# Gated mix of a transformer layer: four hidden banks, grouped products and gates, residual add one step later

## The chip, the cores and the metric

The kernel runs on one core of a Trainium2 chip. The metric is the device time of one execution in microseconds (us), lower is better. The engines are named as in the profile: PE multiplies matrices, DVE, ACT and POOL work on vectors, SP issues transfers. Each engine runs its own instructions in order and waits for others by semaphores; a semaphore named `x_ready` counts up when an x is ready, one named `x_taken` when its buffer is free again.

## What is computed

The whole kernel computes four pre-norm layers (attention-like block and feed-forward block each) on 4096 tokens of 128 features, in float32. The change touches the last part of the first block: four branches (a short filter, a long filter, a delta-rule output and the direct values) are mixed per token and head, with weights from a small gate network that sees the normed hidden state and four statistics of each branch.

```python
NH, DV, FLOOR = 4, 32, 0.05
def _stats(x):
    mean = jnp.mean(x, -1, keepdims=True)
    var = jnp.var(x, -1, keepdims=True)
    am = jnp.mean(jnp.abs(x), -1, keepdims=True)
    l2 = jnp.linalg.norm(x, axis=-1, keepdims=True)
    return jnp.concatenate([mean, var, am, l2], -1)
...
stats_vec = jnp.concatenate([_stats(local_short), _stats(local_long), _stats(delta_out), _stats(v_direct)], -1)
hs_exp = jnp.broadcast_to(hidden_states[:, :, None, :], (B, L, NH, HID))
gate_in = jnp.concatenate([hs_exp, stats_vec], -1)
h1 = jax.nn.gelu(gate_in @ mlp_w1 + mlp_b1, approximate=False)
logits = h1 @ mlp_w2 + mlp_b2
probs = jax.nn.softmax(logits / jnp.exp(log_temp), -1)
probs = FLOOR + (1.0 - 4.0 * FLOOR) * probs
o = probs[..., 0:1] * local_short + probs[..., 1:2] * local_long + probs[..., 2:3] * delta_out + probs[..., 3:4] * v_direct
o = o * jax.lax.rsqrt(jnp.mean(o * o, -1, keepdims=True) + EPS) * o_norm_w
return o.reshape(B, L, NH * DV) @ Wo
```

The result is added to the residual stream.

## The kernel before

The residual stream `xT` and the normed one `xnT` stay on the chip for the whole kernel as [128 features, 4096 tokens]; the stages follow one another, each closed by a barrier of all engines. The stage `gated_mix` (tiles named `l0g_...`) goes over the tokens in 8 sequences of 512 columns, b = 0 to 7. It is a software pipeline: in step `at`, every engine runs a list of functions written out by hand, for different sequences. Sequence b has its statistics made in step b, its gate network run in step b + 1, its weights and mix in step b + 2, and its norm, output product and residual add in step b + 3. There are 11 steps, `at` from 0 to 10. The order of the calls in the loops over `at` is the order of the work on each engine, and no engine overtakes itself.

In one full step, in order:

- DVE: `means` (L846, L848), `mean_square` (L853), `absolutes` (L857), `normed` (L861 to L867), `logits` (L871 to L875), `variances` (L881 to L884), `weights` (L888 to L895), `weigh` (L899 to L902), `add_half` (L908), `finish` (L918, the residual add, which reads the output product in `ps_y`), `turn_stats` (L914, which transposes the statistics `st` into `stF` for PE).
- ACT: `square_out` (L753), `take_logits` (L758), `absolutes` (L763), `root` (L769), `exponent` (L773), `squares` (L778, L782), `norm_out` (L787), `hidden` (L794, the four Gelus, one for each head), `norms` (L798, the square root that completes the statistics of the current sequence). Between functions of different kinds it loads tables (ACT_TABLE_LOAD).
- POOL: `center` (four subtractions, L826, after L848) and its part of the mix (`weigh`, L832, L834, after L895).
- PE: for each of four heads a hidden product in two parts, the shared input part (L718, weight `w1a`) and the statistics part, with 32 rows of contraction for each head (L721, weight `w1b`); for each head a gate product (L729) that fills 32 of 128 output partitions of `ps_l`; and the output product (L734). A float32 product shows as two passes in the trace.

PE's results lie in PSUM, in banks of 512 float32 columns. `ps_h` has two banks, so the head number n = 4b + h uses bank n % 2, and the input part of head n waits until the Gelu of head n - 2 has read that bank. `h1`, the Gelus' output, has two buffers as well. PE's loop body is

```python
if live(at - 1):
    hidden(at - 1, 0)
    hidden(at - 1, 1)
if live(at - 3):
    output(at - 3)
if live(at - 1):
    for h in range(H):
        gate(at - 1, h)
        if h + 2 < H:
            hidden(at - 1, h + 2)
```

so that the gate of head 0 stands behind the output product, and the hidden product of head 2 behind the gate of head 0.

Of the kernel before, what the change touches and what calls it, by code (L numbers as in the profile page):

```python
# [133 lines left out]
def l0_attn(nc, xT, xnT, c, t):  # L134
# [10 lines left out]
    with ExitStack() as outer:  # L145
        ph = Phase(nc, outer, "l0a")
        k, v = ph.sb("k", [P, TOK]), ph.sb("v", [P, TOK])
        heads, tri = ph.sb("heads", [P, L0_H]), ph.sb("tri", [P, 3, L0_C])
        loaded = ph.sem("loaded")
        with nc.Block() as block:  # L150
            @block.sync
            def _(sp):
                sp.dma_start(heads[:], t["heads4"]).then_inc(loaded, 16)
                sp.dma_start(tri[:], t["tri32"]).then_inc(loaded, 16)
                sp.wait_ge(loaded, 16 * 2)
        clear(nc, ph.sems)
        with ExitStack() as inner:
            ph = Phase(nc, inner, "l0d")
            q, att, tt = (ph.sb(n, [P, TOK]) for n in ("q", "att", "tt"))
            beta = ph.sb("beta", [P, NSEQ * L0_N])  # L160
            delta_inputs(nc, xnT, t, q, k, v, att, tt, beta, heads, tri)
            short, long = ph.sb("short", [P, TOK]), ph.sb("long", [P, TOK])
            delta_inverse(nc, tt, t, v, short, long)
            delta_chunks(nc, q, k, v, att, tt, beta, heads, tri)
            delta_scan(nc, q, k, att, tt, heads)
            gated_mix(nc, xT, xnT, t, (short, long, k, v))

# [490 lines left out]

def gated_mix(nc, xT, xnT, t, branches):

# [3 lines left out]
    with ExitStack() as ctx:  # L664
        ph = Phase(nc, ctx, "l0g")
        w1a, w1b, w2, wo = ph.sb("w1a", [P, P]), ph.sb("w1b", [P, P]), ph.sb("w2", [P, C]), ph.sb("wo", [P, P])
        b1, b2, temp, onorm, eps = (ph.sb(n, [P, 1]) for n in ("b1", "b2", "temp", "onorm", "eps"))
        xc, sq, ab = (ph.sb(n, [P, 4, SEQ]) for n in ("xc", "sq", "ab"))
        sums, sumc, msq, sumsq = (ph.sb(n, [P, 4, N]) for n in ("sums", "sumc", "msq", "sumsq"))
        st, stF = ph.sb("st", [P, 2, N, C]), ph.sb("stf", [P, 2, SEQ])  # L670
        h1 = ph.sb("h1", [P, 2, SEQ])
        lg, lgK = ph.sb("lg", [P, SEQ]), ph.sb("lgk", [P, N, C])
# [4 lines left out]
        osq, oT, oF = ph.sb("osq", [P, SEQ]), ph.sb("ot", [P, SEQ]), ph.sb("of", [P, SEQ])  # L677
        ps_h, ps_l, ps_y = (ph.ps(n, [P, 2, SEQ]) for n in ("psh", "psl", "psy"))
        (loaded, temp_ready, mean_ready, centered, absed, abs_taken, squared, sq_taken, msq_ready, sumsq_ready, norm_ready, st_ready, h_ready, h1_ready,
# [25 lines left out]
        live = lambda b: 0 <= b < NSEQ  # L705
        STEPS = NSEQ + 3
        stat = lambda b, s: st[:, b % 2, :, 0:16].rearrange("p n (x s) -> p x s n", s=4)[:, :, s, :]
# [6 lines left out]
        def _(pe):  # L714
            def hidden(b, h):
                n = b * H + h
                at_least(pe, h1_ready, n - 1)
                pe.matmul(ps_h[:, n % 2, :], w1a[:], cols(xnT, b), start=True, stop=False)  # L718
                if h == 0:
                    pe.wait_ge(st_ready, b + 1)  # L720
                pe.matmul(ps_h[:, n % 2, :], w1b[h * C:(h + 1) * C, :], stF[h * C:(h + 1) * C, b % 2, :], start=False, stop=True,  # L721
                          tile_position=(h * C, 0)).then_inc(h_ready, 1)

            def gate(b, h):
                n = b * H + h
                pe.wait_ge(h1_ready, n + 1)
                if h == 0:
                    at_least(pe, lg_ready, b - 1)
                pe.matmul(ps_l[h * C:(h + 1) * C, b % 2, :], w2[:], h1[:, n % 2, :], start=True, stop=True).then_inc(l_done, 1)  # L729

# [5 lines left out]
            for at in range(STEPS):  # L736
                if live(at - 1):
                    hidden(at - 1, 0)
                    hidden(at - 1, 1)
                if live(at - 3):  # L740
                    output(at - 3)
                if live(at - 1):
                    for h in range(H):
                        gate(at - 1, h)
                        if h + 2 < H:
                            hidden(at - 1, h + 2)

        @block.scalar
        def _(act):
# [5 lines left out]
            def take_logits(b):  # L755
                act.wait_ge(l_done, H * (b + 1))
                at_least(act, lg_taken, b)
# [31 lines left out]
            def hidden(b):  # L789
                for h in range(H):  # L790
                    n = b * H + h
                    act.wait_ge(h_ready, n + 1)
                    at_least(act, l_done, n - 1)
                    act.activation(h1[:, n % 2, :], ps_h[:, n % 2, :], ACT.Gelu, bias=b1[:]).then_inc(h1_ready, 1)  # L794

# [47 lines left out]
        def _(dve):  # L843
# [76 lines left out]
            for at in range(STEPS):  # L920
                if live(at):
                    means(at)
                if live(at - 3):
                    mean_square(at - 3)
# [8 lines left out]
                if live(at - 2):  # L933
                    weights(at - 2)
                    weigh(at - 2)
                    add_half(at - 2)
                if live(at - 3):
                    finish(at - 3)
                if live(at):
# [1696 lines left out]
```

## Time and profile before

| what | us |
|---|---|
| median of 3 timed runs | 3734.8 |
| lowest, highest of them | 3731.42, 3751.38 |
| the profiled execution, its own time | 3729.7 |
| span of the profiled execution, first to last instruction | 3727.9 |
| the stage `gated_mix`, from its first transfers to its last instruction | 453 to 676 of the span |

Over the whole span PE is busy for 2864.9 us (77%), DVE for 2064.9 (55%), ACT for 1811.3 (49%) and POOL for 1140.0 (31%). These are means over many stages with different limits; the stage in question is 6% of the span. So it is read by itself: the busy time of its steps, its table of waits, and the order in time within a step. In the order in time, a number in brackets is how long the engine had been idle before the instruction, and behind the arrow stands what ended that.

### The profile page before, as it was taken

To read this page: it belongs to the slowest core of one execution; us is meant where nothing else is said; L and a number is where in the kernel's file an instruction comes from. 1 tells how busy PE (TensorE), PEld (TensorE's weight loads), DVE (VectorE), ACT (ScalarE), POOL (GpSimd) and SP (SyncE) were. 2 spreads that over 40 slices of the span, in tenths; PEclk is the share of its full clock that TensorE was granted. 3 is DMA by queue.
4 is the path that set the end of the run, shared out by engine and by line. 5 is a ranking of instruction groups with operands and counts; after the bars stand their busy time and mean duration, and the time that the engine had idled before them with its cause. 6 is when DMAs were issued, how large, how long until landed. Compare 5 with 4: busy or idle time off the path is not lost. (4 is left out here: it accounts for less than half of the span.)

```text
span 3727.9 us, 48528 instructions
## 1 busy us (share of the span) xinstructions
PE 2864.9 (77%) x15668; PEld 1356.7 (36%) x15668; DVE 2064.9 (55%) x3806; ACT 1811.3 (49%) x3830; POOL 1140.0 (31%) x1089
## 2 busy tenths in 40 slices
PE   6888866548888688867888766649997698886787
PEld 3588711212222344432444422434443122222433
DVE  3664367346773566633666523545555488863577
ACT  5617455415555566652666643322223067776222
POOL 0150323033432588810888600150000423300000
PEclk8988968757888899978999988869999589998799
DMA  1051000022220000000000000000000222200000
GB/s 37 23 85 13 3 0 0 5 55 53 53 54 2 20 1 1 2 7 19 1 1 1 1 7 5 1 27 1 0 0 10 51 53 53 48 7 1 22 0 23
DMA packets 87307, 69.65 MB, mean 19 GB/s; under 512 B 42936, under 2 KB 80592, under 8 KB 86832
## 3 DMA queue, kind: packets, MB, share of 16 engines
q1 hardware_dynamic: 87088, 66.93, 8.6%
q8 instruction: 113, 1.85, 0.2%
q14 instruction: 106, 0.87, 0.1%
HBM read 47.51 MB, written 19.40 MB: 18 GB/s over the span
## 5 line engine op out<-in xcount | busy, mean ns | idle before, releaser
L1277 DVE TENSOR_REDUCE l3a_mx<-l3a_psa 128x1 f32<-128x512 f32 x512 | 320.6, 685 | 107.0 <-PE l3a_psa L1126 103.4
L1216 ACT ACTIVATE l3a_pt<-l3a_pss 128x512 f32<-128x512 f32 x512 | 270.8, 602 | 93.3 <-PE l3a_pss L1136 89.9
L1274 DVE CUSTOM_DVE_ANT_0 l1a_psa<-l1a_psa,l1a_maskw 128x384 f32<-128x384 f32 (+3 forms) x512 | 239.1, 521 | 133.1 <-PE l1a_psa L1126 130.7
L2143 PE MATMUL l1l_psm<-l1l_w,l1l_h 128*128 128x512 f32 x512 | 260.8, 634 | 35.9 <-POOLq L2360 33.7
L1216 ACT ACTIVATE l1a_pt<-l1a_pss 128x256 f32<-128x256 f32 (+3 forms) x512 | 190.1, 449 | 156.8 <-PE l1a_pss L1136 154.2
L2245 ACT ACTIVATE l1l_p<-l1l_pss,l1l_bias,l1l_rn 128x128 f32<-128x128 f32 x512 | 228.0, 454 | 34.4 <-DVE l1l_bias L2314 16.9
L1711 ACT ACTIVATE l2fx_sg<-l2fx_psa 128x512 f32<-128x512 f32 (+1 forms) x136 | 81.3, 598 | 241.4 <-PE l2fx_psa L1656 241.4
L2367 POOL TENSOR_TENSOR l1l_rn<-l1l_ss,l1l_half 128x16 f32<-128x16 f32 x64 | 187.2, 2925 | 10.0 <-issue 9.4
L2379 POOL TENSOR_TENSOR l1l_turnable<-l1l_prod 128x256 f32<-128x256 f32 x256 | 180.4, 726 | 30.8 <-issue 30.5
L2294 DVE TENSOR_REDUCE l1l_ss<-l1l_sq 128x8 f32<-128x512 f32 x128 | 87.5, 686 | 156.4 <-ACT l1l_sq L2228 156.0
L1126 PE MATMUL l3a_psa<-l3a_kst,l3a_qst 48*128 48x512 bf16 x512 | 145.6, 425 | 26.2 <-DMA l3a_kst<-l3a_scratch 19.4
L2304 DVE TENSOR_TENSOR l1l_prod<-l1l_psm,l1l_tables 128x1024 f32<-128x1024 f32 x128 | 156.7, 1224 | 15.8 <-issue 12.7
L1126 PE MATMUL l1a_psa<-l1a_kst,l1a_qst 48*128 48x384 bf16 (+3 forms) x512 | 129.4, 367 | 35.8 <-DMA l1a_kst<-l1a_scratch 25.0
L1311 POOL TENSOR_SCALAR_AFFINE_SELECT l1a_pt<-l1a_pt 128x512 f32<-128x512 f32 x128 | 81.5, 637 | 233.3 <-ACT l1a_pt L1216 230.9
L1758 DVE TENSOR_TENSOR l2fx_lt<-l2fx_sg,l2fx_psb 128x512 f32<-128x512 f32 x128 | 88.0, 687 | 113.4 <-PE l2fx_psb L1656 107.3
L1136 PE MATMUL l3a_pss<-l3a_qst,l3a_kst 50*128 50x512 bf16 x512 | 126.1, 395 | 25.7 <-ACT l3a_pt L1216 23.6
L1151 PE MATMUL l3a_pso<-l3a_pt,l3a_v 128*32 128x512 f32 x1024 | 139.4, 619 | 0.0
L1136 PE MATMUL l1a_pss<-l1a_qst,l1a_kst 50*128 50x256 bf16 (+3 forms) x512 | 114.0, 342 | 30.8 <-ACT l1a_pt L1216 23.7
L1678 PE MATMUL l2fx_pso<-l2fx_gated,l2f_wo 128*128 128x512 f32 x256 | 132.2, 597 | 2.6 <-DVE l2fx_gated L1765 2.6
L2391 POOL TENSOR_TENSOR l1l_p<-l1l_p,l1l_r 128x1024 f32<-128x1024 f32 x64 | 121.4, 1897 | 41.4 <-DVE l1l_r L2319 30.8
L2143 PEld LDWEIGHTS l1l_psm<-l1l_w,l1l_h 128*128 128x128 f32 x512 | 89.0, 193 | 120.9 <-issue 75.8
L2234 ACT COPY l1l_v<-l1l_psm 128x512 f32<-128x512 f32 x128 | 75.2, 587 | 101.1 <-PE l1l_psm L2143 92.0
(531 smaller groups left out, 6443.7 us busy)
## 6 DMA issues: line engine op xcount, KB each, us to landing
l1a_scratch<-l1a_parts SPq DMA_DIRECT2D x8, 768.0 KB, 3.5
l1a_qst<-l1a_scratch SPq DMA_DIRECT2D x96, 64.0 KB
l1a_kst<-l1a_scratch SPq DMA_DIRECT2D x96, 64.0 KB
l3a_scratch<-l3a_parts SPq DMA_DIRECT2D x8, 768.0 KB, 3.4
l3a_qst<-l3a_scratch SPq DMA_DIRECT2D x96, 64.0 KB
l3a_kst<-l3a_scratch SPq DMA_DIRECT2D x96, 64.0 KB
l0t_w<-in_L_attn_toeplitz SPq DMA_DIRECT2D x32, 80.0 KB, 2.1
l_a_scratch<-l0d_tt SPq DMA_DIRECT2D x1, 2048.0 KB, 6.3
```

Of the source, the lines that this page charges most:

```text
L1126: pe.matmul(ps_a[:, (n * G + g) % RING, 0:width(qt)], qst[rows, s % NSTACK, i, qt * P:(qt + 1) * P], kst[rows, s % NSTACK, i, 0:width(qt)] ...
L1136: pe.matmul(ps_s[:, (n * G + g) % RING, q_from(kt):SEQ], kst[rows, s % NSTACK, i, kt * P:(kt + 1) * P], qst[rows, s % NSTACK, i, q_from(kt ...
L1151: mm = pe.matmul(ps_o[32 * g:32 * (g + 1), q_from(kt):SEQ], v[:, s % 2, kt, half * G + g, e, :, :].rearrange("p a d -> p (a d)"), pt[:, n ...
L1216: act.activation(pt[:, n % NPT, g, q_from(kt):SEQ], ps_s[:, (n * G + g) % RING, q_from(kt):SEQ], ACT.Exp, scale=SCALE).then_inc(exped, 1)
L1274: dve.tensor_tensor_reduce(ps_a[:, (n * G + g) % RING, 0:wd], ps_a[:, (n * G + g) % RING, 0:wd], maskw[:, SEQ - wd:], 1.0, -3e38, ALU.add, ...
L1277: dve.tensor_reduce(of, ps_a[:, (n * G + g) % RING, 0:wd], AX.X, ALU.max).then_inc(a_taken, 1)
L1678: pe.matmul(ps_o[:, r, :], O, gated[0:m, n % NBUF, :], start=(u == 0), stop=(u == NU - 1 and not more)).then_inc(out_done, 1)
L2143: mm = pe.matmul(ps, h[:, b % 2, first:first + P], w[:, part * INNER:(part + 1) * INNER], start=True, stop=True)
L2245: act.activation(p[:, n % 2, e, i, :], ps_s[:, e, i, :], ACT.Exp, bias=bias[:, n % 2, e, i:i + 1], scale=rn[:, n % 4, 2 * i + e:2 * i + e ...
L2304: dve.tensor_tensor(prod[:, which].rearrange("p a (h d) -> p a h d", d=D), ps.unsqueeze(1).to_broadcast([P, 2, H, D]), tables[:, qt, which ...
L2367: pool.tensor_tensor(rn[:, n % 4], ss[:, n % 4], half[:], ALU.pow).then_inc(rn_ready, 1)
L2379: tt = pool.tensor_tensor(out[:, :, u, :], straight[:, :, u, :], crossed[:, :, 1 - u, :], ALU.add)
```

## The change

- `ps_h` gets four banks and `h1` four buffers, one for each head. The functions `hidden` and `gate` of PE become `hidden_inputs` (the input parts of four heads), `hidden_stats` (their statistics parts) and `gates` (the four gate products, after all four Gelus, with one increment of `l_done` at the end).
- PE's step is now: `hidden_stats` and `gates` of sequence at - 1, `output` of at - 3, `hidden_inputs` of sequence `at`, for use in the next step. The output product thus comes after the gates.
- DVE's `finish` moves from before `turn_stats` to the next step, between `means` and `mean_square`; there are 12 steps instead of 11.
- ACT's order of functions stays; `take_logits` waits for one increment per sequence, and the Gelus for the gates of the sequence before.
- The three work buffers `xc`, `sq`, `ab` no longer have memory of their own: they lie over `q`, `att` and `tt` of the stages before, which nothing reads any more.

The diff, without the change of the loop counts and of the call's arguments in the caller:

```diff
@@ -665,17 +665,18 @@
-        xc, sq, ab = (ph.sb(n, [P, 4, SEQ]) for n in ("xc", "sq", "ab"))
+        xc, sq, ab = (x[:, 0:4 * SEQ].rearrange("p (x s) -> p x s", x=4) for x in spare)
...
-        h1 = ph.sb("h1", [P, 2, SEQ])
+        h1 = ph.sb("h1", [P, H, SEQ])
...
-        ps_h, ps_l, ps_y = (ph.ps(n, [P, 2, SEQ]) for n in ("psh", "psl", "psy"))
+        ps_h = ph.ps("psh", [P, H, SEQ])
+        ps_l, ps_y = (ph.ps(n, [P, 2, SEQ]) for n in ("psl", "psy"))
...
-        STEPS = NSEQ + 3
+        STEPS = NSEQ + 4
@@ -712,21 +713,23 @@
 
         @block.tensor
         def _(pe):
-            def hidden(b, h):
-                n = b * H + h
-                at_least(pe, h1_ready, n - 1)
-                pe.matmul(ps_h[:, n % 2, :], w1a[:], cols(xnT, b), start=True, stop=False)
-                if h == 0:
-                    pe.wait_ge(st_ready, b + 1)
-                pe.matmul(ps_h[:, n % 2, :], w1b[h * C:(h + 1) * C, :], stF[h * C:(h + 1) * C, b % 2, :], start=False, stop=True,
-                          tile_position=(h * C, 0)).then_inc(h_ready, 1)
-
-            def gate(b, h):
-                n = b * H + h
-                pe.wait_ge(h1_ready, n + 1)
-                if h == 0:
-                    at_least(pe, lg_ready, b - 1)
-                pe.matmul(ps_l[h * C:(h + 1) * C, b % 2, :], w2[:], h1[:, n % 2, :], start=True, stop=True).then_inc(l_done, 1)
+            def hidden_inputs(b):
+                for h in range(H):
+                    at_least(pe, h1_ready, H * (b - 1) + h + 1)
+                    pe.matmul(ps_h[:, h, :], w1a[:], cols(xnT, b), start=True, stop=False, skip_group_check=True)
+
+            def hidden_stats(b):
+                pe.wait_ge(st_ready, b + 1)
+                for h in range(H):
+                    pe.matmul(ps_h[:, h, :], w1b[h * C:(h + 1) * C, :], stF[h * C:(h + 1) * C, b % 2, :], start=False, stop=True,
+                              tile_position=(h * C, 0), skip_group_check=True).then_inc(h_ready, 1)
+
+            def gates(b):
+                pe.wait_ge(h1_ready, H * (b + 1))
+                at_least(pe, lg_ready, b - 1)
+                for h in range(H):
+                    mm = pe.matmul(ps_l[h * C:(h + 1) * C, b % 2, :], w2[:], h1[:, h, :], start=True, stop=True, tile_position=(0, h * C))
+                mm.then_inc(l_done, 1)
 
             def output(b):
                 pe.wait_ge(o_ready, b + 1)
@@ -735,15 +738,12 @@
 
             for at in range(STEPS):
                 if live(at - 1):
-                    hidden(at - 1, 0)
-                    hidden(at - 1, 1)
+                    hidden_stats(at - 1)
+                    gates(at - 1)
                 if live(at - 3):
                     output(at - 3)
-                if live(at - 1):
-                    for h in range(H):
-                        gate(at - 1, h)
-                        if h + 2 < H:
-                            hidden(at - 1, h + 2)
+                if live(at):
+                    hidden_inputs(at)
 
         @block.scalar
         def _(act):
@@ -753,7 +753,7 @@
                 act.activation(osq[:], mix[:, b % 2, :], ACT.Square).then_inc(mix_squared, 1)
 
             def take_logits(b):
-                act.wait_ge(l_done, H * (b + 1))
+                act.wait_ge(l_done, b + 1)
                 at_least(act, lg_taken, b)
                 act.activation(lg[:], ps_l[:, b % 2, :], ACT.Identity, scale=temp[:], bias=b2[:]).then_inc(lg_ready, 1)
 
@@ -788,10 +788,9 @@
 
             def hidden(b):
                 for h in range(H):
-                    n = b * H + h
-                    act.wait_ge(h_ready, n + 1)
-                    at_least(act, l_done, n - 1)
-                    act.activation(h1[:, n % 2, :], ps_h[:, n % 2, :], ACT.Gelu, bias=b1[:]).then_inc(h1_ready, 1)
+                    act.wait_ge(h_ready, H * b + h + 1)
+                    at_least(act, l_done, b)
+                    act.activation(h1[:, h, :], ps_h[:, h, :], ACT.Gelu, bias=b1[:]).then_inc(h1_ready, 1)
 
             def norms(b):
                 act.wait_ge(sumsq_ready, b + 1)
@@ -920,6 +919,8 @@
             for at in range(STEPS):
                 if live(at):
                     means(at)
+                if live(at - 4):
+                    finish(at - 4)
                 if live(at - 3):
                     mean_square(at - 3)
                 if live(at):
@@ -934,8 +935,6 @@
                     weights(at - 2)
                     weigh(at - 2)
                     add_half(at - 2)
-                if live(at - 3):
-                    finish(at - 3)
                 if live(at):
                     turn_stats(at)
```

## Rows read from the trace of the kernel before

**Rows 1.** Step 5: length; PE, PEld, DVE, ACT, POOL busy us (instructions); clock; DMA

```profile
566.70:590.80 24.10, 15.40 (x27) 3.60 (x26) 18.16 (x27) 13.52 (x23) 8.70 (x7) 0.79 0.00 1
```

**Rows 2.** Waits of the stage: who waited for whom; us, times, longest

```profile
ACT l0g_h L794 <- PE l0g_psh L721: 53.9, 16, 5.4
DVE l0g_stf L914 <- ACT l0g_st L798: 28.5, 8, 9.4
DVE l0g_sumc L881 <- ACT l0g_sq L782: 21.2, 8, 2.8
```

**Rows 3.** Order in time, end of step 5: start us, us, engine, line, [idle before]

```profile
580.23 1.27 ACT L794 ACTIVATE l0g_h<-l0g_psh,l0g_b 128x512 f32<-128x512 f32 x2
...
585.18 0.69 ACT L794 ACTIVATE l0g_h<-l0g_psh,l0g_b 128x512 f32<-128x512 f32 x1 [3.69 <-PE l0g_psh L721]
...
587.03 0.69 DVE L908 TENSOR_TENSOR l0g_mix<-l0g_mix,l0g_half 128x512 f32<-128x512 f32 x1
...
587.63 0.68 DVE L918 TENSOR_TENSOR main_xT<-main_xT,l0g_psy 128x512 f32<-128x512 f32 x1
...
588.26 0.69 ACT L794 ACTIVATE l0g_h<-l0g_psh,l0g_b 128x512 f32<-128x512 f32 x1 [2.39 <-PE l0g_psh L721]
...
590.43 0.61 ACT L753 ACTIVATE l0g_osq<-l0g_mix 128x512 f32<-128x512 f32 x1
590.68 0.71 DVE L914 STREAM_TRANSPOSE l0g_stf<-l0g_st 128x512 f32<-128x512 f32 x1 [2.36 <-ACT l0g_st L798]
...
593.17 0.62 ACT L763 ACTIVATE l0g_ab<-l0a_v 128x512 f32<-128x512 f32 x1
```

**Rows 4.** Order in time, steps 1 and 2 of the stage

```profile
480.42 1.27 ACT L794 ACTIVATE l0g_h<-l0g_psh,l0g_b 128x512 f32<-128x512 f32 x2
...
491.28 0.71 DVE L914 STREAM_TRANSPOSE l0g_stf<-l0g_st 128x512 f32<-128x512 f32 x1 [9.40 <-ACT l0g_st L798]
...
494.52 2.28 DVE L857 TENSOR_REDUCE l0g_st<-l0g_ab 128x64 f32<-128x2048 f32 x1
...
517.82 0.71 DVE L914 STREAM_TRANSPOSE l0g_stf<-l0g_st 128x512 f32<-128x512 f32 x1 [6.87 <-ACT l0g_st L798]
```

**Rows 5.** Order in time, PE at the lower clock level

```profile
507.44 2.07 PE L721 MATMUL l0g_psh<-l0g_stf,l0g_w1b 32*128 32x512 f32 x2
...
509.44 1.92 PE L729 MATMUL l0g_psl<-l0g_h,l0g_w 128*32 128x512 f32 x2
...
578.97 2.08 PE L734 MATMUL l0g_psy<-l0g_of,l0g_wo 128*128 128x512 f32 x2 [8.36 <-ACT l0g_of L787]
```

**Rows 6.** Order in time, PE in the l3a stage: four column tiles

```profile
3101.33 1.07 PE L1151 MATMUL l3a_pso<-l3a_pt,l3a_v 128*32 128x512 f32 x8
```

**Rows 7.** One line's instructions, L2304: duration ns min/median/max, first and last start

```profile
L2304 DVE TENSOR_TENSOR l1l_prod<-l1l_psm,l1l_tables x128: 1211/1225/1226, 1249.9 to 2112.1; 128x1024 f32<-128x1024 f32 x128
```

**Rows 8.** Order in time, DVE beside POOL in step 5

```profile
572.97 0.77 DVE L864 TENSOR_TENSOR l0g_mix<-l0g_mix,l0g_rms 128x512 f32<-128x512 f32 x1
...
573.15 1.52 POOL L826 TENSOR_TENSOR l0g_xc<-l0a_v,l0g_st 128x512 f32<-128x512 f32 x1
...
582.17 1.07 POOL L832 TENSOR_TENSOR l0g_half<-l0a_k,l0g_pr 128x512 f32<-128x512 f32 x1 [7.50 <-DVEq L895]
582.19 1.61 DVE L899 TENSOR_TENSOR l0g_mix<-l0d_short,l0g_pr 128x512 f32<-128x512 f32 x1
```

**Rows 9.** Order in time, end of step 8 and step 9

```profile
645.48 1.27 ACT L794 ACTIVATE l0g_h<-l0g_psh,l0g_b 128x512 f32<-128x512 f32 x2
...
649.66 0.69 DVE L908 TENSOR_TENSOR l0g_mix<-l0g_mix,l0g_half 128x512 f32<-128x512 f32 x1
...
653.95 0.62 ACT L753 ACTIVATE l0g_osq<-l0g_mix 128x512 f32<-128x512 f32 x1
...
655.19 0.78 ACT L758 ACTIVATE l0g_lg<-l0g_psl,l0g_b,l0g_temp 128x512 f32<-128x512 f32 x1 [0.62 <-PE l0g_psl L729]
...
657.28 0.31 ACT L769 ACTIVATE l0g_rms<-l0g_ms,l0g_eps 128x16 f32<-128x16 f32 x1
```

More of the change, by code:

```diff
@@ L165, in l0_attn @@
             delta_scan(nc, q, k, att, tt, heads)
-            gated_mix(nc, xT, xnT, t, (short, long, k, v))
+            gated_mix(nc, xT, xnT, t, (short, long, k, v), (q, att, tt))
 L0_H, L0_C = 4, 32
@@ L655, in _, with gated_mix @@
                 dve.tensor_tensor(at(o, n), at(o, n), of_all(ps_o, n), ALU.add).then_inc(o_taken, 1)
-def gated_mix(nc, xT, xnT, t, branches):
+def gated_mix(nc, xT, xnT, t, branches, spare):
     H, C, N = L0_H, L0_C, L0_N
```

## The prediction, made before the changed kernel was run

> **What bounds the kernel now.** The change lies in one stage of a one-core kernel whose stages follow each other behind barriers, so the stage is read alone: 459 us to 676 us of the span. I first read the busy time by stretches of one pipeline step [rows 1]. A step takes 24.1 us; DVE is busy for 18.2 of it, PE for 15.4, ACT for 13.5, POOL for 8.7. No engine is full, so a loop of waits sets the step. Next, the table of waits for the stage [rows 2]: the largest rows belong to engines with time to spare (ACT waits 53.9 us in total for the hidden products of PE). What counts is the waiting of DVE, the fullest engine, and it has two large rows: 28.5 us before L914 (the transpose of the statistics), for ACT's L798, and 21.2 us before L881, for ACT's squares.
>
> Then the order in time of one step [rows 3]. ACT issues two Gelus, stands still for 3.7 us until PE delivers the third head, then 2.4 us for the fourth, loads a table, takes the square root of L798, and only then DVE, done with L918 since 588.31, may start L914 at 590.68. The stalls come from two hidden banks: a head's products can't begin until an older head has been read, and gate and hidden products alternate on PE. So the loop is DVE's work in the step, plus ACT's late L798.
>
> **The change part by part.** I count from the profiled execution: 3729.7 us, span 3727.9 us and 1.8 us around it.
>
> (a) *Four banks.* For `hidden` on ACT all four heads are ready beforehand, and the four Gelus run without a gap. Two take 1.27 us, the second starting some 0.58 us after the first (1.27 less the 0.69 of one), so four take 1.27 + 2 x 0.58 = 2.43 us: from 580.23 to 582.66 instead of 588.95 [rows 3]. From the end of the last Gelu to L914's start the trace has 590.68 - 588.95 = 1.73 us (table load, L798, semaphore), so L914 could start at 584.4. But DVE's own work, L908, ends at 587.72. DVE is late next, and L914 starts there, behind a drain of about 0.07 us. So in a full step the whole wait goes, and no more: ACT being earlier still buys nothing.
>
> Over the stage: 28.5 us in 8 waits [rows 2]. The first, in step 0, has no Gelus before it and stays (28.5 less the other seven, about 0.3). In step 1 DVE has little to do: Gelus from 480.42 to 482.85, L914 at 484.58 instead of 491.28 [rows 4]; 6.7 of its 9.4 us go and 2.7 stay. The six others, 28.5 - 0.3 - 9.4 = 18.8 us together (6.87 in step 2 [rows 4], 2.36 in step 5 [rows 3]), go but for the drain. Sum: 28.5 - 0.3 - 2.7 - 6 x 0.07 = **25.1 us**.
>
> (b) *Is PE in time?* From the end of the Gelus PE now does four gates, `output`, four input products, and after L914 four statistics products. Four gates at once: the only rows with four 32-column products back to back are L1151's, whose eight passes took 1.07 us [rows 6], as long as one product alone; at the lower level a lone gate takes 1.92 us [rows 5]. So gates 1.9 to 2.0, `output` 2.1, inputs 8.0, statistics between 2.1 (side by side) and 8.0 (one by one): 20.1 us at most, while the fourth Gelu of the next step is due about 22.2 - 0.7 = 21.5 us after. The 22.2 is the new step: 24.06 less the wait of 2.3, plus the 0.44 of (d). It fits even if the clock never rises; in the step of [rows 1] 0.79 of it was granted. For statistics with 32 rows each I know no row; the Trainium skill (TensorE: Matmul & The Clock Gate, Part 3: Packing small matmuls) measured 3.07x for four such tiles, which as an estimate makes 8.0 us into 2.6; the sum is the same by both.
>
> (c) *`take_logits` now needs four gates that start only after the last Gelu.* In a full step ACT reaches it about 0.6 us after L908 ends, some 5.6 us after the Gelus; the gates take 2. Hidden. In step 2 there is no such cover: ACT comes to it at 484.5, the gates end at 484.9, the absolutes, queued behind it on ACT, end near 487.8, and DVE's L857 is due at 494.52 - 6.7 = 487.8 [rows 4]. Cost between 0 and 5.0 us (gates one by one at the lower level, 489.95); I take 0, by the row of L1151.
>
> (d) *`finish`, one DVE add of 0.68 us (0.60 from start to start [rows 3]) with one semaphore increment, moves past `turn_stats` and `means`*; steps 4 to 8 have it, now of an older sequence, before `mean_square`, `normed` and all behind them, step 3 has none, so its sum over the stage is nil. It waits for `output`, which PE moved behind the gates: ready some 4 us after the Gelus, needed 8.4 after (L914 at 587.79, `means` and its scaling 3.2). Nothing there. Beside it POOL now runs `center`. An add with one operand in PSUM isn't slowed by POOL: L2304 keeps within 1211 to 1226 ns over 128 instances in a stage in which POOL is the busy engine [rows 7]. But L864 slides 0.60 us later against POOL. Now it starts at 572.97, ahead of POOL's fourth subtraction, which takes 1.52 us where POOL's L832, on the same shape, takes 1.07 [rows 8]. Then it would start at 573.57, after POOL's start at 573.15, and I price it by L899, which starts with POOL's L832 and ends 0.56 us after that has ended [rows 8]: 573.15 + 1.07 + 0.56 = 574.78 instead of 573.74 + 0.60 = 574.34. **Loss 0.44 us** in each of steps 4 to 7, 1.8 us; ends 0 (it isn't slowed) and 3.4 us (as much as L899, 1.61 - 0.77 each).
> The Trainium skill (SBUF — State Buffer, Who interferes with whom) says the same of both: a VectorE instruction with two SBUF inputs and a GpSimd one that reads SBUF exclude each other, one with a single SBUF input is free. By it the loss is these 1.8 us, by L864's own row alone (0.77 us while POOL ran) it would be nil.
>
> (e) *The drain.* In step 9 nothing but the chain counts. Now ACT is in the Gelus of sequence 7 until its square of the mix, L753, at 653.95, and the root starts at 657.28 [rows 9]: 3.33 us, of which 0.62 is a wait for gates. Then the Gelus end at 645.48 + 2.43 = 647.91, L908 at 650.35, the square starts at 650.4, and 2.7 us later, at 653.1, ACT is ready for the root. DVE's `finish` stands ahead of `mean_square` and waits for gates (647.9 to 649.9) and `output` (to 651.9), ends at 652.6; `mean_square` ends 653.2, the root starts at 653.25. **Gain 4.0 us**; ends 4.2 (higher clock) and -1.1 (gates one by one at the lower level: `finish` ends at 657.7). The added twelfth step holds only the last `finish`, which was last before too: nil.
>
> (f) Work buffers laid over q, att and tt: same instructions on same shapes, behind a barrier; nil. One l_done increment for four: nil.
>
> **Sum:** 25.1 - 1.8 + 4.0 = 27.3 us, 3702.4 us against 3729.7. The three timed runs have a median of 3734.8, 5.1 above the profiled execution, the lowest 1.7 above it; with the profiled one the four centre on 3733.1, and I forecast the time of such runs: **3706 us**, 0.7% less.
>
> **Rivals.** *Gates one after another, clock rising as before.* Against it stand L1151's rows; for it, that L1151 runs in a stage with a busier PE. Gates take 5.9 us (two at 1.9, two at 1.05). In full steps that is still covered. In step 2 they cost 3.9 us, in the drain 3.0 of the 4.0. Saving 20 us: 3713 us.
>
> *PE becomes the bound: slower.* Gates one by one and the lower level throughout: 8.0 + 2.1 + 8.0 + 8.0 = 26.1 us from Gelus to the last statistics, plus 0.7 for its Gelu: a step of 26.8 instead of 24.1, +13.5 us over steps 3 to 7, against 6.7 us of step 1 and about 2 of step 2, nothing in the drain: 5 us slower, 3738 us. It decides from 21.5 us of PE work on. For it: PE's work is gathered into one burst with about ten idle microseconds before it, and after 8.4 us of idling L734 runs at the lower level [rows 5]. Against it: the 1.07 us of [rows 6], and 0.79 granted [rows 1]. The Trainium skill (TensorE: Matmul & The Clock Gate, Why this matters for your kernels) warns of idle gaps between bursts, which bring the clock down; the trace agrees with its 2.08 us for L734, and this rival is what the rule would do here.
>
> *DVE doesn't go on.* The wait moves to another place on DVE: L857 behind ACT's absolutes (they end 3.4 us after the square starts, 590.43 to 593.79 [rows 3]; L857 comes 4.5 us after L908, its 3.24 us after L914 in [rows 4] and two adds or reductions of 0.6; so 1.1 us of slack, 0.5 in step 3) or L881, whose 2.6 us each I leave as they are, growing by POOL's delay. Were each of six steps to lose 1.5 us so, the saving is 18 us: 3715 us.
>
> **How the numbers follow.** Forecast 0.70, rivals in order 0.12, 0.06, 0.12. The forecast's own range, with the ends of (c), (d), (e) and 5 us for the runs, is 3697 to 3716; the two rivals that save 18 to 20 us end near 3722 with the same 5 us. I give 3696 to 3724. Half a per cent (18.7 us) is about what can be told from no change: the forecast is beyond it nearly always, the first and third rival in every third case, so faster 0.74, within 0.21, slower 0.05.
>
> **What would show it.** Steps near 22.2 us; no wait before L914 after step 1; four Gelus in 2.4 us; eight gate passes in 1.1 to 2.0 us; L864 near 1.2 us in steps 4 to 7; root of step 9 about 3 us after the end of L908. I am wrong if ACT still waits for L721 in the Gelus, if L758 waits for gates in full steps, or if DVE waits before L857 or the moved add.

## The result and the profile after

The changed kernel takes **3700.6 us** (median of 9 runs, 3691.8 to 3714.4); the kernel before took 3730.2 us on the same occasions (9 runs, 3722.9 to 3751.4). The ratio is **0.992**, 95% interval 0.9898 to 0.9941: 0.8% faster. The profiled execution of after has a span of 3700.3 us.

Line numbers of after are one lower than those of before from L788 on (L793 for L794, L913 for L914, L917 for L918), PE's lines are new: L719 inputs, L724 statistics, L731 gates, L737 output. The work buffers now carry the names of the memory they lie on (l0d_q, l0d_att, l0d_tt).

First the waits of the stage, the view of [rows 2] (who waited for whom: us in total, times, longest):

```profile
PE l0g_psl L731 <- ACT l0g_h L793: 91.3, 8, 14.2
...
DVE l0g_sumc L880 <- ACT l0d_att L782: 21.1, 8, 2.8
...
DVE main_xT L917 <- PE l0g_psy L737: 4.1, 2, 2.9
...
DVE l0g_stf L913 <- ACT l0g_st L797: 3.0, 2, 2.7
```

The 28.5 us before the transpose are 3.0 now, 2.7 of it in one step. ACT no longer waits for PE before the Gelus; PE waits for them instead (91.3 us), which costs nothing, since PE is ahead. The wait before the reduction of the squares is what it was.

Then the busy time by stretches, as in [rows 1]: the whole stage and its step 5 (length; PE, PEld, DVE, ACT, POOL busy with their instructions; clock; DMA):

```profile
459.29:647.42 188.13, 75.06 (x208) 23.69 (x208) 147.84 (x208) 111.19 (x178) 66.43 (x56) 0.66 0.00 0
569.50:591.70 22.20, 8.91 (x29) 3.00 (x28) 18.54 (x26) 13.40 (x23) 8.25 (x7) 0.69 0.00 1
```

The stage, measured from its first channel reduction (L846, L845 in after) to the end of its last residual add, took 215.77 us before (459.69 to 675.46) and takes 188.13 now: **27.64 us less**. This length is the measure in all that follows. The rest of the span, which no edit touches, lay between 3500 and 3531 us in the executions shown here, so a single time can't rank two kernels that differ by a few microseconds, while the steps in the stage repeat to some hundredths.

The order in time around step 5 (start us, us, engine, line, operation, tiles, count, idle before it and its releaser):

```profile
560.03 2.29 DVE L880 TENSOR_REDUCE l0g_sumc<-l0d_att 128x64 f32<-128x2048 f32 x1 [2.60 <-ACT l0d_att L782]
...
561.92 2.42 ACT L793 ACTIVATE l0g_h<-l0g_psh,l0g_b 128x512 f32<-128x512 f32 x4
...
564.40 1.94 PE L731 MATMUL l0g_psl<-l0g_h,l0g_w 128*32 128x512 f32 x8 [14.13 <-ACT l0g_h L793]
...
566.26 2.08 PE L737 MATMUL l0g_psy<-l0g_of,l0g_wo 128*128 128x512 f32 x2
...
568.13 4.11 PE L719 MATMUL l0g_psh<-main_xnT,l0g_w1a 128*128 128x512 f32 x8
...
568.71 0.69 DVE L907 TENSOR_TENSOR l0g_mix<-l0g_mix,l0g_half 128x512 f32<-128x512 f32 x1
...
569.50 0.71 DVE L913 STREAM_TRANSPOSE l0g_stf<-l0g_st 128x512 f32<-128x512 f32 x1
...
572.17 1.14 PE L724 MATMUL l0g_psh<-l0g_stf,l0g_w1b 32*128 32x512 f32 x8
...
572.74 0.68 DVE L917 TENSOR_TENSOR main_xT<-main_xT,l0g_psy 128x512 f32<-128x512 f32 x1
...
576.03 1.07 POOL L825 TENSOR_TENSOR l0d_q<-l0a_v,l0g_st 128x512 f32<-128x512 f32 x1
...
576.44 1.20 DVE L863 TENSOR_TENSOR l0g_mix<-l0g_mix,l0g_rms 128x512 f32<-128x512 f32 x1
```

Against [rows 3]: the four Gelus are one group of 2.42 us, the transpose follows L907 without an idle time, the moved add (L917) waits for nothing. The eight passes of the gates took 1.94 us, as long as one gate alone at the lower clock level [rows 5], and the eight of the statistics 1.14. PE is done at 573.3, 9.0 us after the Gelus, and then idles: the granted clock of the step fell from 0.79 to 0.69, and in this step it cost nothing, since PE is late for nobody. L863 takes 1.20 us instead of 0.77 [rows 8]; it now starts at 576.44, when POOL's L825 has been running since 576.03.

### The profile page after: what moved, and what is told of

It is laid out like the page before. It is cut to its first block and busy times, and to the rows that moved or that the text cites. A ratio compares the mean times of both kernels' runs of the same rounds, so it can differ in the third digit from the quotient of the medians.

```text
span 3700.3 us, 48438 instructions
## 1 busy us (share of the span) xinstructions
PE 2800.3 (76%) x15580; PEld 1353.5 (37%) x15668; DVE 2064.8 (56%) x3806; ACT 1807.5 (49%) x3830; POOL 1136.9 (31%) x1089
## 5 line engine op out<-in xcount | busy, mean ns | idle before, releaser
L1100 POOL MEMSET l3a_kst<- 128x12288 bf16 x1 | 10.3, 10342 | 373.0 <-POOLq L50 373.0
```

## The experiments

Steps are counted from one transpose to the next (step 1 is the first); all in us.

| kernel | stage | steps 1, 2, 3 | steps 4 to 6 | step 7 | rest |
|---|---|---|---|---|---|
| before | 215.77 | 20.44, 26.54, 24.57 | 24.23, 24.06, 23.98 | 23.93 | 36.87 |
| after | 188.13 | 13.73, 19.75, 21.17 | 22.21, 22.20, 22.20 | 22.57 | 33.15 |
| e1, banks without PE's new order | 196.59 | 17.30, 19.76, 21.79 | 21.78, 21.77, 21.78 | 22.13 | 39.13 |
| e2, add at its old place | 186.70 | 13.73, 19.76, 21.77 | 21.78, 21.78, 21.79 | 22.13 | 32.81 |
| e3, gates one by one | 197.27 | 13.74, 23.27, 22.22 | 22.23, 22.22, 22.22 | 22.57 | 37.65 |

("Rest" is from the eighth transpose to the end, the drain; before the first transpose lie 11.15 us in each. e1, e2, e3, e5, e7, e8, e10 and e11 ran once each; their times of the whole kernel, in this order, were 3711.5, 3688.8, 3730.3, 3694.7, 3710.1, 3753.8, 3741.8 and 3743.3 us. They scatter with the rest of the span, and only the stage is read from them.)

**Four banks, without PE's new order.** To the kernel before are given four banks and four `h1` buffers (with the shared work buffers, which make room), and the order on PE that they permit: the hidden products of all four heads come ahead of `output`, each head's input and statistics products together, and the four gates come one behind the other after `output`:

```diff
-                at_least(pe, h1_ready, n - 1)
-                pe.matmul(ps_h[:, n % 2, :], w1a[:], cols(xnT, b), ...
+                at_least(pe, h1_ready, n - 3)
+                pe.matmul(ps_h[:, h, :], w1a[:], cols(xnT, b), ...
...
-                    hidden(at - 1, 0)
-                    hidden(at - 1, 1)
+                    for h in range(H):
+                        hidden(at - 1, h)
...
-                        if h + 2 < H:
-                            hidden(at - 1, h + 2)
```

> The kernel before with four hidden banks and four h1 buffers only (work buffers laid over q, att, tt to make room); PE issues hidden 0 to 3, output, gates, per head as before; the residual add stays in its old place. Read by the stage's length, from the first reduction of DVE to the end of the last residual add: 215.8 us before, 188.1 after the change. Theory (the wait before the transpose came from two banks, nothing else): the wait of 2.4 us per full step goes, full steps take 21.8 us, 0.4 less than after the change, because the add isn't moved; step 1 wins only 3 of 6.7 us, since input and statistics products of four heads (2.0 us each) now follow the transpose one after another; stage 190 us, between 187 and 192. Rival (the gain came from issuing products and gates of four heads together): the Gelus still wait for products, full steps stay above 23.5 us, stage above 200 us.

The stage took 196.59 us, outside what was expected. Full steps are 21.8, so four banks with this order take the whole stall out of them; the miss lies in step 1 (17.30, transpose waits 6.27) and in the drain (39.13). The order in time of that drain, e1 (L722 statistics, L719 inputs, L735 output, L730 gates):

```profile
619.50 2.07 PE L722 MATMUL l0g_psh<-l0g_stf,l0g_w1b 32*128 32x512 f32 x2 [3.48 <-DVE l0g_stf L913]
621.50 2.08 PE L719 MATMUL l0g_psh<-main_xnT,l0g_w1a 128*128 128x512 f32 x2
...
633.52 2.08 PE L735 MATMUL l0g_psy<-l0g_of,l0g_wo 128*128 128x512 f32 x2
...
633.63 0.69 ACT L793 ACTIVATE l0g_h<-l0g_psh,l0g_b 128x512 f32<-128x512 f32 x1 [3.32 <-PE l0g_psh L722]
...
635.53 1.94 PE L730 MATMUL l0g_psl<-l0g_h,l0g_w 128*32 128x512 f32 x8
635.63 0.69 DVE L917 TENSOR_TENSOR main_xT<-main_xT,l0g_psy 128x512 f32<-128x512 f32 x1 [5.15 <-PE l0g_psy L735]
```

After the transpose three input products still have to be made, between the statistics products, at 2.0 us each: the last Gelu waits for them, and `output` and gates stand behind them, with the residual add and the logits behind those. What I expected hadn't reckoned with this drain.

**The residual add back before the transpose** (the rest of the change stays):

```diff
-                if live(at - 4):
-                    finish(at - 4)
...
+                if live(at - 3):
+                    finish(at - 3)
                 if live(at):
                     turn_stats(at)
```

> The kernel after the change with the residual add back in its old place, ahead of the transpose of the statistics, in the same step as its output product; eleven steps. Theory (the moved add costs by pushing L863 behind POOL's fourth subtraction, and the output product is early enough anyway): full steps of 21.8 us instead of 22.2, L863 back at 0.77 us and POOL's fourth subtraction at 1.52 us, no wait before the add; stage 186.3 us. Rival (the add had to move, since its output product now comes behind the gates): DVE waits before the add in full steps, 1 us or more each, stage 190 us or more.

186.70 us, 1.43 *less* than after. The one row that changes, L863 in step 5 of e2:

```profile
573.07 0.77 DVE L863 TENSOR_TENSOR l0g_mix<-l0g_mix,l0g_rms 128x512 f32<-128x512 f32 x1
```

So the deferral costs 0.41 to 0.44 us in each of the steps 4 to 7, as (d) said; with the 0.60 that step 3 wins by having no add and 0.34 more in the drain, that makes the 1.43. And its purpose, to let the add escape the later output product, isn't needed: in e2 the add waits in no full step. e1 and e2 have the same full steps and differ by 9.89 us, 3.57 in step 1 and 6.32 in the drain: that is what PE's new order brings (input products a step ahead, statistics products side by side, gates before `output`). The 27.64 us are therefore 19.18 from the banks with e1's order (215.77 - 196.59), 9.89 from the new order, and -1.43 from the moved add. e1's four gates run side by side as well (the 1.94 us above), which two `h1` buffers did not allow. What the banks would bring without that, and how the 9.89 divide among the three parts of the new order, no run shows.

**Gates one after another.** Each gate waits for the one before it, the rest is after:

```diff
+                    at_least(pe, l_done, H * b + h)
-                    mm = pe.matmul(ps_l[h * C:(h + 1) * C, b % 2, :], ...
+                    pe.matmul(ps_l[h * C:(h + 1) * C, b % 2, :], ...).then_inc(l_done, 1)
```

> The kernel after the change, but each gate product waits until the one before has ended, so that four never run side by side; same products. Theory (gates have 5.6 us of cover in a full step, none in step 2 and in the drain): four gates take 6.3 to 8 us instead of 1.9; step 2 grows by 4 to 6 us, step 9 by 3 to 4, full steps by 0 to 1.6 us each; stage 196 us, between 194 and 204. Rival (PE's order is nowhere on the path): stage within 1 us of 188.1.

197.27 us. Order in time of e3, step 2 and drain (L732 is the gates):

```profile
482.08 6.43 PE L732 MATMUL l0g_psl<-l0g_h,l0g_w 128*32 128x512 f32 x8 [9.21 <-ACT l0g_h L793]
...
488.55 0.78 ACT L758 ACTIVATE l0g_lg<-l0g_psl,l0g_b,l0g_temp 128x512 f32<-128x512 f32 x1 [4.90 <-PE l0g_psl L732]
...
491.43 2.29 DVE L856 TENSOR_REDUCE l0g_st<-l0d_tt 128x64 f32<-128x2048 f32 x1 [4.33 <-ACT l0d_tt L763]
...
636.65 0.69 DVE L917 TENSOR_TENSOR main_xT<-main_xT,l0g_psy 128x512 f32<-128x512 f32 x1 [4.85 <-PE l0g_psy L737]
```

This is the first rival, made real: ACT's logits wait for the gates, the absolutes behind them come late, DVE waits before L856. Side by side the gates are worth 9.1 us, 3.52 in step 2, 1.05 in step 3, 4.50 in the drain, and nothing in the steps 4 to 7, where 5.9 to 6.7 us of gates are covered as well as 1.9.

**Is there a point from which PE becomes the bound?** In after each input product is issued four, and six times over, each overwriting the one before (lines from L720 on count one more than in after):

```diff
+                    for _ in range(6):
-                    pe.matmul(ps_h[:, h, :], w1a[:], cols(xnT, b), start=True, ...
+                        pe.matmul(ps_h[:, h, :], w1a[:], cols(xnT, b), start=True, ...
```

> The kernel after the change, but PE issues each input product of the gate network four times into the same bank, 12 more products in a step (10.3 us at the higher clock). Theory (PE has 10.8 us to spare in a full step, between the end of the statistics products and the next Gelus): full steps stay at 22.2 us; step 2 and the drain, where there is less to spare, grow by 1.4 and 3.8 us; stage 193 us, between 190 and 197. Rival (PE is near to the bound): full steps of 24 us or more, stage above 200 us.

> As the run with four input products for each head, but with six, 20 more products in a step (17.2 us at the higher clock). Theory: now the loop from Gelu over gates, output, inputs and statistics to the next Gelu is the longer one, 9.0 + 17.2 + 2.4 us: full steps of 28.7 us, ACT waiting for the statistics products ahead of the Gelus, DVE before the transpose as in the kernel before; stage 235 us, between 225 and 245. Rival (PE's work lies beside the rest whatever its amount): full steps below 24 us.

With 12 more products the stage took 192.93 us: full steps of 22.22 to 22.23 as in after, 0.7 us lost in step 2 (1.4 expected) and 3.9 in the drain (3.8 expected). With 20 more it took 238.17, 22.4 us longer than before the change, with steps of 26.3 to 27.9. One step of the latter, busy time as above, and its order in time (L725 statistics, L732 gates, L738 output, L720 inputs):

```profile
567.54:593.83 26.29, 23.80 (x67) 9.47 (x65) 18.56 (x27) 13.25 (x23) 8.26 (x7) 0.97 0.00 0
```

```profile
567.83 20.76 PE L720 MATMUL l0g_psh<-main_xnT,l0g_w1a 128*128 128x512 f32 x48
588.52 1.14 PE L725 MATMUL l0g_psh<-l0g_stf,l0g_w1b 32*128 32x512 f32 x8
592.15 1.72 PE L732 MATMUL l0g_psl<-l0g_h,l0g_w 128*32 128x512 f32 x8 [2.49 <-ACT l0g_h L794]
593.81 2.08 PE L738 MATMUL l0g_psy<-l0g_of,l0g_wo 128*128 128x512 f32 x2
593.83 0.71 DVE L914 STREAM_TRANSPOSE l0g_stf<-l0g_st 128x512 f32<-128x512 f32 x1 [4.15 <-ACT l0g_st L798]
```

PE now stands only for the Gelus (2.49 us), and DVE waits 4.15 before the transpose again: the second rival exists, but at 23.8 us of PE's work in a step (23.80 and 2.49 make up the 26.29), 2.6 times the 9.0 us of after. The point of 21.5 us that I had worked out lies between this and the 18.4 us of the kernel with 12 more (gates from 562.42, statistics to 580.80 in its step 5). Its Gelu term was too small, though: I allowed 0.7 us for the fourth Gelu alone, but all four statistics products end together, so all four Gelus stand behind them, and PE waits 2.49. By these rows the point is, as an estimate, 22.2 - 2.49 = 19.7 us. The steps of e8 are shorter than the 28.7 that I expected because at a granted clock of 0.97 the 24 products took 0.865 us each and the rest of PE's work 6.5 us (23.80 - 20 x 0.865), not the 9.0 of after.

**The wait that stayed.** DVE still waits 2.60 us in each full step before L880, for ACT's squares; they stand on ACT behind the exponential (L773), which waits 4.0 us for DVE's logits. e4 issues the squares first; e5 puts the residual add into the wait instead (between `logits` and `variances`); e9 does both; e6 is e4 with the add at its place of e2.

```diff
-                if live(at - 2):
-                    exponent(at - 2)
                 if live(at):
                     squares(at)
+                if live(at - 2):
+                    exponent(at - 2)
```

> The kernel after the change with two functions of ACT exchanged: the squares of the centered branches come ahead of the exponential, so that they no longer stand behind its wait for DVE's logits. Theory (what is left in the loop is DVE's work plus its 2.6 us wait before L880 for the squares): that wait goes in steps 2 to 7, about 2.0 us in step 2 and 2.55 in the others, full steps take 19.7 us; stage 173.4 us, time 42 us below the kernel before (ratio 0.989). Rival (another wait is right behind: the absolutes of ACT, POOL's subtractions or the Gelus): DVE waits at L856 or L913 instead and the stage stays above 183 us.

> The kernel after the change with the residual add put between the logits and the variances of DVE, where DVE waits 2.6 us for ACT's squares in every full step. Theory (DVE's waits and work make the step, and an add inside a wait costs nothing): full steps of 21.16 us, that is 22.2 less 0.60 for the add and 0.44 for L863, which is no longer pushed behind POOL; L880's wait falls from 2.6 to 2.0 us; about 0.5 us less in the drain; stage 183.5 us. Rival (the step's length is set by ACT or PE by now): full steps stay at 21.8 us as with the add in its old place, stage 186 us or more.

> The kernel after the change with both edits that shortened the step: ACT's squares ahead of the exponential, and the residual add in its old place. Theory (the two add up, since one takes away a wait and the other a collision with POOL, both on DVE): full steps of 19.1 us, stage 171.3 us, ratio to the kernel before 0.988, between 0.986 and 0.990. Rival (with a shorter step the output product, behind the gates, comes too late for the add in its old place): DVE waits up to 1 us before the add in full steps, stage 173 us or more.

> The kernel after the change with ACT's squares ahead of the exponential and the residual add, of the sequence four steps back, between DVE's logits and variances. Theory (with the squares early DVE has no wait left; the add in its old place had to wait 0.26 us for its output product, here it has none, and L863 stays ahead of POOL): full steps of 19.1 us, stage 171.0 us, ratio to the kernel before 0.988, between 0.985 and 0.991. Rival (the step is by now set by ACT or POOL): full steps of 19.45 us as with the add in its old place, stage 172.8 us.

| kernel | stage | full step | us, median | ratio, 95% |
|---|---|---|---|---|
| e4 | 173.01 | 19.53 | 3687.2 (3 rounds) | 0.988 (0.9843 to 0.9916) |
| e5 | 183.87 | 21.19 | one time, 3694.7 | |
| e6 | 172.78 | 19.45 | 3692.0 (5 rounds) | 0.9883 (0.9854 to 0.9913) |
| e9 | 170.84 | 19.10 | 3682.4 (5 rounds) | 0.9866 (0.9841 to 0.989) |

e4 came out as expected: 15.1 us off the stage, L880 without a wait in full steps; so did e5 and e9. e6 came out nearer to its rival (172.78 us, where the theory said 171.3 and the rival 173 or more): the step is now so short that the add, back before the transpose, waits 0.21 to 0.26 us for the output product in steps 3 to 6. Order in time of e6:

```profile
578.00 2.03 PE L737 MATMUL l0g_psy<-l0g_of,l0g_wo 128*128 128x512 f32 x2
579.16 0.69 DVE L907 TENSOR_TENSOR l0g_mix<-l0g_mix,l0g_half 128x512 f32<-128x512 f32 x1
...
580.06 0.69 DVE L917 TENSOR_TENSOR main_xT<-main_xT,l0g_psy 128x512 f32<-128x512 f32 x1 [0.21 <-PE l0g_psy L737]
```

Here a deferral of the add does pay, if it is put where POOL isn't met. In e9 it stands behind the logits; one of its steps, order in time, then busy time:

```profile
567.72 0.77 DVE L863 TENSOR_TENSOR l0g_mix<-l0g_mix,l0g_rms 128x512 f32<-128x512 f32 x1
...
570.40 0.68 DVE L917 TENSOR_TENSOR main_xT<-main_xT,l0g_psy 128x512 f32<-128x512 f32 x1
571.00 2.28 DVE L880 TENSOR_REDUCE l0g_sumc<-l0d_att 128x64 f32<-128x2048 f32 x1
571.40 0.26 ACT L773 ACTIVATE l0g_pr<-l0g_pr 128x64 f32<-128x64 f32 x1
```

```profile
542.27:561.37 19.10, 8.21 (x26) 2.63 (x25) 18.03 (x27) 13.86 (x23) 8.70 (x7) 0.65 0.01 1
```

DVE is busy for 18.03 of 19.10 us and waits for nobody: the full steps are now bound by DVE's own work. e9 has the shortest stage; by the time of the whole kernel it can't be told from e4 and e6, whose ratios have overlapping intervals.

**The same exchange without the change.** e10 issues the squares first in the kernel before:

> The kernel before with ACT's squares ahead of the exponential, nothing else. Theory (with two banks the step ends when ACT's L798 does, so taking DVE's wait before L881 away helps only as far as ACT's Gelus start earlier; the squares end about 0.6 us after POOL's last subtraction, then comes the table for the exponential, so the Gelus start 1.4 us earlier in full steps and 0.5 us in step 2): full steps of 22.7 us, the wait before L914 grows to 3.5 us, stage 208 us, between 206 and 210. Rival (waits of DVE are additive): the 2.6 us go in full, full steps of 21.5 us, stage 201 us.

212.06 us: 3.7 us less where after gained 15.1, and outside the range expected. The order in time of its step 5 shows where the freed wait went; the line by itself below is the third head's input product (L718) in step 5 of the kernel before:

```profile
573.87 2.28 DVE L881 TENSOR_REDUCE l0g_sumc<-l0g_sq 128x64 f32<-128x2048 f32 x1
...
577.04 1.26 ACT L794 ACTIVATE l0g_h<-l0g_psh,l0g_b 128x512 f32<-128x512 f32 x2
...
579.64 2.08 PE L718 MATMUL l0g_psh<-main_xnT,l0g_w1a 128*128 128x512 f32 x2
...
582.80 0.69 ACT L794 ACTIVATE l0g_h<-l0g_psh,l0g_b 128x512 f32<-128x512 f32 x1 [4.49 <-PE l0g_psh L721]
...
588.30 0.71 DVE L914 STREAM_TRANSPOSE l0g_stf<-l0g_st 128x512 f32<-128x512 f32 x1 [4.47 <-ACT l0g_st L798]
```

```profile
582.82 1.27 PE L718 MATMUL l0g_psh<-main_xnT,l0g_w1a 128*128 128x512 f32 x2
```

No wait before L881, but the one before L914 grew to 4.47 (2.36 in [rows 3]; over the stage 40.5 us where it was 28.5): with two banks the products and Gelus bound the step, and DVE only waits elsewhere. The Gelus do start 1.4 us earlier, as expected, 12.2 us after the step's first transpose (564.84) instead of 13.6. But the third head's input product now runs wholly at the lower clock level, 2.08 us instead of 1.27, and the third Gelu waits 0.80 us longer than in [rows 3]: about the 0.76 by which step 5 (23.46 us) is longer than the 22.7 expected. In step 1, which the exchange should leave alone, the clock rose later too. Busy time of step 1, before and then e10:

```profile
470.83:491.28 20.45, 16.19 (x24) 3.77 (x24) 8.09 (x10) 10.40 (x17) 4.17 (x4) 0.67 0.00 0
```

```profile
469.83:493.27 23.44, 19.20 (x24) 4.22 (x24) 8.09 (x11) 10.37 (x17) 4.17 (x4) 0.58 0.00 0
```

These 3.0 us are most of the miss: with step 1 as in the kernel before the stage would take, as an estimate, 212.06 - 2.99 = 209.1 us, inside the range. Steps 3 to 7, added up, won 6.0 us here, where in after the same exchange won 13.4.

**The shared work buffers alone.** e11 lays xc, sq and ab over q, att and tt in the kernel before, and does nothing else:

> The kernel before with the work buffers xc, sq and ab laid over q, att and tt, nothing else. Theory (where a work buffer lies costs nothing): stage 215.8 us, within 0.5. Rival (part of the gain came from the placement): stage below 214 us.

215.13 us against 215.77, within a few hundredths the same from step 3 on (24.53, 24.22, 24.05, 23.98, 23.93). Steps 1 and 2 came out as 23.39 and 23.04 instead of 20.44 and 26.54 because the clock rose at another moment (46.43 and 46.98 together): it was 0.58 and 0.78 in these steps where the kernel before had 0.67 and 0.62. The memory itself costs nothing, as (f) said. Four `h1` buffers with work buffers of their own were not run.

## Why the prediction was right

The forecast of 3706 us stands 5.4 above the median of 3700.6. The sum of 27.3 us met 27.64 in the stage. Of the 5.4 us, 0.2 are rounding and 2.9 the reference: I had put the kernel before at 3733.1, and with nine runs it is 3730.2. Another 0.3 is the sum, and 2.0 lie outside the stage (the medians differ by 29.6), within the scatter of the rest of the span. Step by step, the saving by the prediction's own terms and as measured (the prediction had the waits of steps 2 to 7 as one sum of 18.8; they are taken singly here from the same trace):

| stretch | predicted from | predicted | measured |
|---|---|---|---|
| step 1 | 6.7 of the 9.40 | 6.7 | 6.71 |
| step 2 | 6.87 - 0.07 | 6.8 | 6.79 |
| step 3 | 2.87 - 0.07, and no add | 3.4 | 3.40 |
| steps 4 to 7 | their waits (9.06 together) less 4 x 0.07 and 4 x 0.44 | 7.0 | 7.02 |
| drain | 4.0, less one add of 0.60 | 3.4 | 3.72 |

This agreement to hundredths is with the one execution of the kernel before from which the sum was made. In e11, which does the same work, step 1 is 2.95 us longer and step 2 3.50 shorter, by the clock; with the longer value in both, the same change would have won 3 us more. That part is luck.

(a) *Banks.* Held in each step: four Gelus in 2.42 us (2.43 worked out), 2.69 us left before the transpose of step 1, none after; DVE's own work was next, as I had it. e1 shows that four banks, with the order they permit, do this in full steps.

(b) *PE in time.* Held with far more room than I gave it: 9.0 us of work against a bound of 20.1. Both unknowns came out at their good ends, and statistics with 32 rows each run side by side like the gates. Order in time of after, first the statistics of step 0, at the lower level, where [rows 5] has 2.07 us for one such product, then four input products of step 4, one after another at the higher level:

```profile
471.20 2.09 PE L724 MATMUL l0g_psh<-l0g_stf,l0g_w1b 32*128 32x512 f32 x8 [6.23 <-DVE l0g_stf L913]
...
545.59 3.60 PE L719 MATMUL l0g_psh<-main_xnT,l0g_w1a 128*128 128x512 f32 x8
```

The Trainium skill (TensorE: Matmul & The Clock Gate, Part 3: Packing small matmuls) has 3.07x for four row tiles. Here it depends on the measure: four times one product alone is 4 x 2.07 / 2.09, or 3.96x; against four full products in a row (one takes 1.12 us, like one with 32 rows) it is 3.60 / 1.14, or 3.16x, close to the page. That PE can become the bound e8 shows, but it took 20 extra products a step.

(c) *Logits behind gates.* Cost 0 held, by a narrow margin. Order in time of step 2:

```profile
484.49 0.78 ACT L758 ACTIVATE l0g_lg<-l0g_psl,l0g_b,l0g_temp 128x512 f32<-128x512 f32 x1 [0.43 <-PE l0g_psl L731]
...
487.41 2.28 DVE L856 TENSOR_REDUCE l0g_st<-l0d_tt 128x64 f32<-128x2048 f32 x1
```

ACT waits 0.43 us, DVE not at all. e3 gives the price of the other end: 3.52 us in step 2 where the rival said 3.9, 4.50 in the drain where it said 3.0, and 1.05 in step 3 where it said nothing (0.25 of waiting before L856 and an L863 of 1.47). It would have saved 18.5 us, not 20: the clock rises while the gates run, but they took 6.43 us in step 2, not 5.9.

(d) *The moved add.* The add itself nothing, L863 0.43 us in each of steps 4 to 7 (0.44 worked out): the mechanism that I took over from L899 is shown by e2, where L863 starts earlier and is back at 0.77. The Trainium skill (SBUF — State Buffer, Who interferes with whom) says that a VectorE instruction with two SBUF inputs contends with a GpSimd one that reads SBUF; the 1.20 of after and the 0.77 of e2 agree with it. The add itself, with one operand in PSUM, took 0.68 us while POOL's subtraction ran. The stage of L2304 [rows 7], from which I took that, is not one in which POOL is the busiest engine, as I wrote: POOL was busy for 580.7 of its 863.1 us, PE for 688.6.

(e) *Drain.* 2.64 us from the end of L907 to the root, where I had 2.9:

```profile
625.92 0.69 DVE L907 TENSOR_TENSOR l0g_mix<-l0g_mix,l0g_half 128x512 f32<-128x512 f32 x1
...
627.77 0.69 DVE L917 TENSOR_TENSOR main_xT<-main_xT,l0g_psy 128x512 f32<-128x512 f32 x1 [1.16 <-PE l0g_psy L737]
627.96 1.28 ACT L769 ACT_TABLE_LOAD   x1
...
629.25 0.31 ACT L769 ACTIVATE l0g_rms<-l0g_ms,l0g_eps 128x16 f32<-128x16 f32 x1
```

The add waits 1.16 us for `output`, which took 1.65 us here, not 2.07, as the clock rose within it. With that, DVE's part is done before ACT's table load, which ends at 629.24, and the root starts right behind the load: this is the 0.3 us by which the sum was short, and that the clock rose there is luck. I had named a wait of DVE before the moved add as a sign of being wrong; the two that there are (1.16 and 2.92 us) lie in the drain, where the sum of (e) has the add wait for `output`, and the longer one is in the kernel before as well. What I hadn't said is on what this gain rests: without PE's new order the drain would be 2.3 us longer than before (e1: 39.13 against 36.87).

(f) *Memory*: nil, by e11.

What I didn't weigh at all is the wait before L881: I took its 21.2 us as given. It was worth 15 us once the banks were there, over half as much as the change itself.

## What to carry to other kernels

Follow the loop that sets a step to its end, and stop the saving where the next engine is late: here seven steps were right to some hundredths, since DVE's own work lay ready in the trace as the next bound. A wait is worth its length only while nothing else is as late: the same exchange of two functions won 6.0 us in steps 3 to 7 before the change and 13.4 after it. Fill and drain are to be costed by themselves: PE's new order brought 3.6 us in step 1 and 6.3 in the drain, and nothing in full steps. And where PE is on the path, a run is compared with another at the same granted clock: in the two-bank kernel the clock's moment alone moved single steps by 3 us, as much as some edits.

## What was unexpected of the hardware

- Four 32-column fp32 products of 512 columns took 1.94 us at the lower clock level (one alone: 1.92 [rows 5]) and 1.06 at the higher (another step of e8; [rows 6] has 1.07); four 32-row ones 2.09 and 1.14. Neither the level nor the direction of the split took away from the four running side by side.
- An idle PE at a lower clock was no loss in full steps: the granted clock of the stage was 0.66 in after (0.73 before), and its step of 22.20 us was DVE's. With two banks a lower clock did cost: the same input product of step 5 took 2.08 us in e10 and 1.27 before, and the third Gelu waited 0.80 us longer.
- DVE's two-input product behind POOL's subtraction ended 0.54 us after POOL did (576.03 + 1.07 against 576.44 + 1.20), close to the 0.56 of L899 [rows 8].
